# A fused decoder kernel: order of the perceptron's first groups, and layout and loads of the attended values

## The diff under test

In the perceptron, VectorE makes the low parts of the first group's x before it centres the second group; W2's load moves behind the loads of tiles 4 to 7, and its high and low parts are made at the end of slot 1. The attention stage stores attended values and sums in arrays laid out by batch. The stage behind it loads the sums in two transfers (batch 0, then the rest) instead of 16 and the attended values of a group in one transfer instead of four; the output weights, the norm's weights and the gate's weights are requested from ScalarE's queue.

```diff
@@ -1444,9 +1444,9 @@
                 sp.dma_start(be1[:], D["l1_be1"]).then_inc(norm_in, 16)
                 for n in range(TILES):
                     if n == GT:
-                        for dst, src in ((b1, "b1"), (b2, "b2"), (g2, "g2"), (be2, "be2")):
+                        for dst, src in ((b2, "b2"), (b1, "b1"), (g2, "g2"), (be2, "be2")):
                             sp.dma_start(dst[:], D["l1_" + src]).then_inc(small_in, 16)
-                    if n == RR:
+                    if n == 2 * GT:
                         sp.dma_start(xb[:], D["l1_W2"]).then_inc(w2_in, 16)
                     if n >= RR:
                         sp.wait_ge(centred, n - RR + 1)
@@ -1535,7 +1535,7 @@
                     if valid(s):
                         for n in tiles(s):
                             high_x(n)
-                    if s == 0:
+                    if s == 1:
                         act.wait_ge(w2_in, 16)
                         act.copy(W["W2h"][:], xb[:]).then_inc(w2h_ready, 1)
 
@@ -1658,7 +1658,7 @@
                     for m8 in range(HC):
                         if valid(s - 1):
                             low_hidden(s - 1, m8)
-                        if valid(s + 1):
+                        if valid(s + 1) and s != 0:
                             if m8 < GT:
                                 centre(GT * (s + 1) + m8)
                             if 1 <= m8 <= GT:
@@ -1668,9 +1668,6 @@
                     if s == -1:
                         v.wait_ge(w1h_ready, 1)
                         v.tensor_tensor(W["W1l"][:], ff[:].rearrange("p (c x) d -> p c (x d)", c=KC), W["W1h"][:].bitcast(F32), ALU.subtract).then_inc(w1l_ready, 1)
-                    if s == 1:
-                        v.wait_ge(w2h_ready, 1)
-                        v.tensor_tensor(W["W2l"][:], xb[:], W["W2h"][:].bitcast(F32), ALU.subtract).then_inc(w2l_ready, 1)
                     for i in range(GT):
                         if valid(s):
                             low_x(GT * s + i)
@@ -1686,6 +1683,15 @@
                                 close_stats(GT * (s - 3) + i - 1)
                     if valid(s - 3):
                         close_stats(GT * (s - 3) + GT - 1)
+                    if s == 0:
+                        for n in tiles(1):
+                            centre(n)
+                            if n > GT:
+                                norm(n - 1)
+                        norm(2 * GT - 1)
+                    if s == 1:
+                        v.wait_ge(w2h_ready, 1)
+                        v.tensor_tensor(W["W2l"][:], xb[:], W["W2h"][:].bitcast(F32), ALU.subtract).then_inc(w2l_ready, 1)
                 v.wait_ge(stats_ready, TILES)
 
 
@@ -2009,9 +2015,9 @@
                     done(ao_ready, sp, 2 * n + f + 1)
                     cols = slice(HALF * f, HALF * (f + 1))
                     for h in range(4):
-                        sp.dma_start(D["AO"][bass.ds(n, 1), HD * h:HD * (h + 1), cols].rearrange("o r c -> (o r) c"),
+                        sp.dma_start(D["AO"][n % BATCH, n // BATCH, HD * h:HD * (h + 1), cols],
                                      ao[32 * h:32 * h + HD, f]).then_inc(stored[f], 16)
-                        sp.dma_start(D["SUM"][bass.ds(n, 1), h:h + 1, cols].rearrange("o r c -> (o r) c"),
+                        sp.dma_start(D["SUM"][n % BATCH, 4 * (n // BATCH) + h:4 * (n // BATCH) + h + 1, cols],
                                      ao[32 * h + HD:32 * h + HD + 1, f]).then_inc(stored[f], 16)
 
                 def body(t, k, r, now, old):
@@ -2328,7 +2334,8 @@
         turned = [ps(f"turned{k}", [P, DIM]) for k in range(2)]
         lp, lg = ps("logits_by_expert", [P, GC]), ps("logits", [P, TILES, EXPERTS])
 
-        small_in, wo_in, sums_in = sem("small_loaded"), sem("wo_loaded"), sem("sums_loaded")
+        small_in, wo_in = sem("small_loaded"), sem("wo_loaded")
+        sums_in = [sem(f"sums_loaded{k}") for k in range(2)]
         ao_in = [sem(f"attended_loaded{k}") for k in range(RING)]
         stored = [sem(f"stored{k}") for k in range(XS)]
         names = ("norm_bias_ready", "weights_split", "inverted", "spread", "scaled", "made", "normed", "x2_ready", "x_ready", "squared",
@@ -2346,30 +2353,24 @@
         with nc.Block() as block:
             @block.sync
             def _(sp):
-                for q in range(QUADS):
-                    for h in range(4):
-                        head = 4 * q + h
-                        sp.dma_start(inv[INV_ROWS * head:INV_ROWS * (head + 1)],
-                                     D["SUM"][BATCH * q:BATCH * (q + 1), h, :].rearrange("b (t k) -> t b k", k=P)).then_inc(sums_in, 16)
-                sp.dma_start(wo[:], D["r_wo"]).then_inc(wo_in, 16)
+                def load_sums(b, c):
+                    sp.dma_start(inv[:, b:c], D["SUM"][b:c].rearrange("b h (t k) -> (h t) b k", k=P)).then_inc(sums_in[min(b, 1)], 16)
 
                 def load(g):
                     b, f = divmod(g, 2)
                     if g >= RING:
                         sp.wait_ge(made, GT * (g - RING + 1))
-                    for q in range(QUADS):
-                        half = slice((q % 2) * 64, (q % 2) * 64 + 64)
-                        sp.dma_start(ao[half, g % RING, q // 2], D["AO"][BATCH * q + b, :, GC * f:GC * (f + 1)])\
-                          .then_inc(ao_in[g % RING], 16)
+                    sp.dma_start(ao[:, g % RING], D["AO"][b, :, :, GC * f:GC * (f + 1)].rearrange("(c q) r s -> (q r) c s", c=KC))\
+                      .then_inc(ao_in[g % RING], 16)
 
                 def store(n):
                     sp.wait_ge(high_ready, 2 * n + 2)
                     sp.wait_ge(low_ready, 2 * n + 2)
                     sp.dma_start(D["XT"][n], xs[:, n % XS].bitcast(F32).rearrange("p s c t -> p (s c) t")).then_inc(stored[n % XS], 16)
 
+                load_sums(0, 1)
                 load(0)
-                sp.dma_start(graw[:], D["r_gate"]).then_inc(small_in, 16)
-                sp.dma_start(n2[:], D["r_n2"]).then_inc(small_in, 16)
+                load_sums(1, BATCH)
                 for g in range(1, RING):
                     load(g)
                 for n in range(TILES):
@@ -2481,6 +2482,9 @@
                     act.wait_ge(logits_made, g + 1)
                     act.copy(lt[:, GT * g:GT * g + GT], lp[0:EXPERTS].rearrange("p (i t) -> p i t", i=GT)).then_inc(logits_copied, 1)
 
+                act.dma_start(wo[:], D["r_wo"]).then_inc(wo_in, 16)
+                act.dma_start(n2[:], D["r_n2"]).then_inc(small_in, 16)
+                act.dma_start(graw[:], D["r_gate"]).then_inc(small_in, 16)
                 act.wait_ge(nb_ready, 1)
                 for n in range(3):
                     normalise(n)
@@ -2519,7 +2523,7 @@
             def _(v):
 
                 def scale(g):
-                    v.wait_ge(ao_in[g % RING], 64 * (g // RING) + 64)
+                    v.wait_ge(ao_in[g % RING], 16 * (g // RING) + 16)
                     for h in range(KC):
                         v.wait_ge(spread, KC * g + h + 1)
                         v.tensor_tensor(ao[:, g % RING, h], ao[:, g % RING, h], wide[h][:], ALU.mult).then_inc(scaled, 1)
@@ -2548,8 +2552,8 @@
                 for h in range(KC):
                     rows = G["EYE"][:, 64 * h:64 * h + 64].rearrange("p (h t o) -> p t h o", t=INV_ROWS, o=1)
                     v.tensor_copy(pick[:, h], bc(rows, [P, INV_ROWS, 8, HD])).then_inc(picked, 1)
-                v.wait_ge(sums_in, 16 * HEADS)
                 for b in range(BATCH):
+                    v.wait_ge(sums_in[min(b, 1)], 16)
                     v.reciprocal(inv[:, b], inv[:, b]).then_inc(inverted, 1)
                     if b == 0:
                         v.wait_ge(small_in, 32)
@@ -2932,8 +2936,8 @@
     D["y"] = nc.dram_tensor("y", (BATCH * SEQ, DIM), F32, kind="ExternalOutput").ap()
     D["R"] = nc.dram_tensor("residual", (BATCH * SEQ, DIM), F32, kind="Internal").ap()
     D["QKV"] = nc.dram_tensor("qkv", (QUADS, TILES, P, 2 * P), F32, kind="Internal").ap()
-    D["AO"] = nc.dram_tensor("attended", (QUADS * BATCH, 4 * HD, SEQ), F32, kind="Internal").ap()
-    D["SUM"] = nc.dram_tensor("sums", (QUADS * BATCH, 4, SEQ), F32, kind="Internal").ap()
+    D["AO"] = nc.dram_tensor("attended", (BATCH, QUADS, 4 * HD, SEQ), F32, kind="Internal").ap()
+    D["SUM"] = nc.dram_tensor("sums", (BATCH, HEADS, SEQ), F32, kind="Internal").ap()
     D["XT"] = nc.dram_tensor("xf_turned", (TILES, P, 2 * KC, P), F32, kind="Internal").ap()
     program(nc, D)
     r = run_bass_kernel_spmd(nc, [{f"in_{n}": a for n, a in A.items()}], core_ids=[0])
```

## The computation

```python
x1 = _layer_norm(x + mha_out, g1, be1)
ff = jax.nn.relu(x1 @ W1 + b1) @ W2 + b2
return _layer_norm(x1 + ff, g2, be2)
...
# self attention: 16 heads of 16 features, causal softmax
o = softmax(q @ k.T) @ v        # the kernel keeps the unscaled sum and the row sums
x = x + o @ wo.T                # attended values divided by their row sums, projected
h = _rms(x, n2_w)               # then the logits of the gate and the experts
```

## Where the time went without the edit

| | us |
|---|---|
| median of 3 runs (lowest, highest) | 2629.16 (2622.38, 2632.42) |
| time of the profiled execution | 2621.28 |
| its span | 2619.6 |
| TensorE busy | 2114.1 (81%) |
| VectorE busy | 1766.3 (67%) |
| ScalarE busy | 1171.1 (45%) |
| mean granted TensorE clock | 0.913 |

### One profiled run, no edit

One profiled execution on the slowest core, in us unless ns is written; L12 is line 12 of the kernel. 1 busy time (PEld: TensorE's weight loads), 2 busy tenths in 40 slices (PEclk: granted clock), 3 DMA queues, 4 the chain that ended last, 5 costly groups with the idle time before them and its releaser, 6 DMA issues. The chain is left out here.

```text
span 2619.6 us, 39018 instructions
## 1 busy us (share of the span) xinstructions
PE 2114.1 (81%) x13674; PEld 1587.1 (61%) x13674; DVE 1766.3 (67%) x3031; ACT 1171.1 (45%) x2326; POOL 587.8 (22%) x674
## 2 busy tenths in 40 slices
PE   4799925554888499946499999999665999999997
PEld 2599814333555279935355555554444888888886
DVE  5577679986677668669778888886365444555443
ACT  2466426441755155325147777777563222222221
POOL 3555400000533124323413333331010000000000
PEclk9899958776999799979779999999877999999999
DMA  3000010000000200013401111110233000000001
GB/s 127 9 1 1 1 51 1 0 1 25 1 21 23 73 25 17 1 65 136 131 11 42 42 42 42 42 34 19 72 137 131 17 6 12 17 18 17 18 1 65
DMA packets 105502, 97.66 MB, mean 37 GB/s; under 512 B 8416, under 2 KB 92128, under 8 KB 104800
## 3 DMA queue, kind: packets, MB, share of 16 engines
q1 hardware_dynamic: 104320, 92.67, 11.4%
q10 hardware_dynamic: 992, 2.49, 0.3%
HBM read 57.00 MB, written 38.01 MB: 36 GB/s over the span
## 5 line engine op out<-in xcount | busy, mean ns | idle before, releaser
L2239 DVE TENSOR_REDUCE attention_negmax<-attention_psum_a 128x2 f32<-128x1024 f32 (+3 forms) x384 | 355.2, 953 | 72.4 <-PE attention_psum_a L2145 41.9
L2275 ACT ACTIVATE attention_weights<-attention_psum_b 128x512 f32<-128x512 f32 (+3 forms) x768 | 322.8, 498 | 125.2 <-PE attention_psum_b L2171 122.3
L2744 ACT ACTIVATE moe_hf<-moe_psum_hidden 128x512 f32<-128x512 f32 x176 | 104.6, 600 | 315.7 <-PE moe_psum_hidden L114 304.8
L2171 PE MATMUL attention_psum_b<-attention_qT,attention_kT 64*128 64x512 f32 (+3 forms) x768 | 209.1, 411 | 6.0 <-ACT attention_weights L2275 3.0
L2139 PE MATMUL attention_psum_a<-attention_kT,attention_qT 64*128 64x512 f32 (+3 forms) x768 | 177.8, 407 | 11.0 <-DVE attention_negmax L2239 6.9
L2171 PEld LDWEIGHTS attention_psum_b<-attention_qT,attention_kT 64*128 64x128 f32 x768 | 103.2, 186 | 117.1 <-ACT attention_weights L2275 91.9
L2084 POOL TENSOR_SCALAR_AFFINE_SELECT attention_weights<-attention_weights 128x512 f32<-128x512 f32 x128 | 81.5, 637 | 382.0 <-ACT attention_weights L2275 382.0
L2185 PE MATMUL attention_psum_pv<-attention_weights,attention_v_in 128*32 128x512 f32 (+3 forms) x1536 | 162.8, 503 | 1.0 <-POOL attention_weights L2084 0.9
L2781 DVE CAST moe_A_high<-moe_hf 128x512 fp32r<-128x512 f32 x128 | 54.6, 426 | 130.6 <-ACT moe_hf L2744 130.4
L2139 PEld LDWEIGHTS attention_psum_a<-attention_kT,attention_qT 64*128 64x128 f32 x768 | 91.1, 191 | 57.9 <-DVE attention_negmax L2239 17.6
L2763 DVE SCALAR_TENSOR_TENSOR X<-moe_psum_out,WT,X 128x192 f32 x128 | 53.4, 417 | 83.5 <-PE moe_psum_out L114 83.5
(11 more groups left out here) (450 smaller groups left out, 6696.5 us busy)
## 6 DMA issues: line engine op xcount, KB each, us to landing
qkv<-qkv_out SPq DMA_DIRECT2D x32, 512.0 KB, 2.9
attention_qk_in<-qkv SPq DMA_DIRECT2D x16, 512.0 KB, 4.0
attention_v_in<-qkv SPq DMA_DIRECT2D x16, 512.0 KB, 4.1
xf_turned<-after_xs SPq DMA_DIRECT2D x32, 256.0 KB, 2.0
moe_xs<-xf_turned SPq DMA_DIRECT2D x8, 1024.0 KB, 6.3
X<-in_x SPq DMA_DIRECT2D x4, 1024.0 KB, 12.2
residual<-cross_l_out SPq DMA_DIRECT2D x32, 128.0 KB, 1.7
mlp_r<-residual SPq DMA_DIRECT2D x32, 128.0 KB, 2.0
```

The source lines that it names most:

```text
L2171: pe.matmul(bank[:, 0:cols.stop - cols.start], kT[q, k, h // 2, j * P:(j + 1) * P], qT[q, k, h // 2, cols], start=True, stop=True).then_in ...
L2239: v.tensor_reduce(nm[:, f, i, 2 * p:2 * p + 2], ring_a[x % 2][:, :, 0:n_cols], AX.X, ALU.max, negate=True)\
L2275: act.activation(pt[:, x % PT, h, lo:HALF], ring_b[(k + y) % 3][:, 0:HALF - lo], ACT.Exp).then_inc(b_read.sem, 1)
L2744: act.activation(hf[:, j % 2], hid[u % RING][:], ACT.Gelu).then_inc(act_read.sem, 1)
```

## Timing with the edit

Faster: a run takes 0.6% less time than it did.

| | before | after |
|---|---|---|
| median of 20 runs each, us | 2625.5 | 2609.6 |
| lowest, highest | 2615.24, 2632.42 | 2602.17, 2615.45 |
| profiled execution: time, span | 2621.28, 2619.6 | 2606.14, 2604.4 |
| mean granted TensorE clock | 0.913 | 0.915 |

The ratio of after to before is 0.994, with a 95% interval of 0.9928 to 0.9951: 15.9 us faster by the medians (12.9 to 18.9 us by the interval). The baseline of 20 runs lies 3.7 us under the three runs that stood at the head of this document. Of the 19 later runs of the kernel before that the first experiments are compared with, one took 2760.71 us at a mean clock of 0.789; it was a slow run and is left out of the ratios.

What follows compares the result with a forecast made beforehand. Both touched stages were taken as bound by their start-up followed by a saturated engine. Savings of 10.0 + 4.5 = 14.5 us of 2629.2 (0.55%) gave 2614 us, range 2603 to 2624.

Steps and rivals of the forecast that it cites:

- First term: Perceptron start: with x's low parts made before the second group's centring, the first hidden product begins 7.7 us earlier.
- Second term: Perceptron: W2's low part goes behind the second group's low parts, into time in which VectorE waited, saving 2.3 us.
- VectorE has room, so nothing is lost later: Perceptron from 945 us on: TensorE is busy 55.00 of 55.00 us, so the start-up saving of 10.0 us stays.
- Third term: Stage behind attention: one transfer of sums instead of sixteen ends the first scaling near 1869.4 instead of 1873.9, 4.5 us.
- The rival of a stage held up by its loads: Behind attention: slow stores or late 512 KB transfers delay all eight groups 3 us each, 24 us; 2643 us, chance 0.03.
- said not to be touched: Expert stage: the forecast left it, like attention, out of the change's effect and gave it no gain.

Runs made afterwards that it cites:

- the first experiments: Against the kernel before, 10 runs each: only the perceptron changes, 2619.55 us; only the layout, transfers and ScalarE's requests, 2621.18 us; before 2627.18 us.
- the second part alone: Layout by batch, merged transfers and ScalarE's requests put on the kernel before, perceptron unchanged: 2621.18 us against 2627.18 us, ratio 0.998.

## Afterwards

### Why the prediction held, and where its terms were off

**Main cause.** The kernel became 15.9 us faster (ratio 0.994, 0.9928 to 0.9951) since two start-ups became shorter. The perceptron's stage became 10.2 us shorter; with its part of the change alone it was 10.3 us shorter. The stage behind attention came to its first projection product 3.7 us earlier and was 3.3 us shorter as a whole; with the sums loaded in two transfers and the rest of the stage as before, the product came 3.7 us earlier too (8.8 us behind the stage's start against 12.5).

**First term, 7.7 us for making the low parts of the first group's x before the second group is centred.** It was right. The prediction put the first hidden product 2.5 us behind the end of W1's low part. It came 2.49 us behind it, where it had been 10.25, so 7.8 us were won. Counted from W1's high part it is 7.4 us (18.8 to 11.4), as the low part itself came 0.4 us later, which it does from trace to trace (6.2 to 6.7 us behind the high part in all eight). With this order alone, and W2's load left where it was, the product came 11.4 us behind the high part too. Moving only W2's load gave 1.6 us by the same count. The late tiles 4 to 7 were a wait that hurt mostly because VectorE stood in it with ready work behind.

**Second term, 2.3 us for W2's low part.** Measured 2.8 us (33.0 to 30.2 us between the first hidden product and the first projection), in a stretch that took 33.0 to 34.0 us in the four traces with the old perceptron. From TensorE's first transposes of the second group, with little work until its hidden products, it took 7.0 us before and 4.4 us after, which is the 2.3 us and a little more. The rest goes with TensorE's clock. Behind the 7.0 us the granted clock was 0.50 (1.2 GHz) and the first hidden product took 0.79 us. Behind the 4.4 us it was still 1.00 (2.4 GHz), the product took 0.50 us, and the clock fell only 0.6 us later, for 3.4 us instead of 6.8. From that product to the first projection it took 12.8 instead of 13.3 us. That a shorter pause also saves part of a slow stretch was left out of the sum.

**"VectorE has room, so nothing is lost later."** This held. TensorE was busy for 55.00 of 55.00 us after the start in both kernels, and the 10.1 us won at the first projection were still 10.2 us at the stage's end.

**Third term, 4.5 us for the sums.** Measured 3.7 us. The step that was mis-sized is the landing: the sums were put at 2.5 us behind the issue, and the reciprocal began 3.0 us after the stage's start, as the transfer took 3.1 us. With the whole second part and the perceptron as before, the reciprocal began at 2.4 us and the gain was 4.4 us. The prediction also left out a wait. It followed the first scaling through the reciprocal and TensorE's spread alone, but before the change VectorE waited 3.07 us for the norm's weights just ahead of that scaling. The term came out near its size since the same sixteen loads stood ahead of these weights, and the two waits ended less than 1 us apart; this part is luck. With the sums left in sixteen transfers, and the single transfer for a group and ScalarE's requests in place, the norm's weights landed early but the projection stood at 12.4 us, for the spread was left. With the sums in two and the three requests left on SyncE, the norm's weights landed 7.0 us behind the start and set the scaling. Two things changed at once with the sums: fewer issues ahead of the reciprocal (one of 0.36 us for 5.43 us), and a reciprocal that needs one batch instead of all four. No run takes them apart; that the reciprocal began 1.4 us behind the last of the sixteen issues says that most of its delay was the issuing. The Trainium skill, "DMA: Bandwidth & Descriptors", section "Issuing engines are not separate DMA queues", says that starting transfers from several engines saves only the sequencer's time for starting them; these traces agree, as ScalarE's requests and the single transfer together brought 0.1 us at the projection while the sixteen issues stood.

**The rival of a stage held up by its loads** (3 us for each group) did not come. From the first to the last projection product it took 56.2 us both before and after. In the other six traces it took 57.8 to 58.5 us, but the loads do not decide it: three of these have this stage as before the change (58.0 to 58.1 us). What the six share is the clock. Where the projection began, it stood at 0.50 for another 3.2 to 4.7 us, and the two kernels with 56.2 us began it at 1.00. The longest body, 58.5 us with the second part alone, has the longest slow stretch (the row gives its length, the busy time of TensorE, weight loads, VectorE, ScalarE and GpSimd, the granted clock, the share of the DMA engines and GB/s):

```profile
1876.10:1880.70 4.60, 4.60 (x18) 4.60 (x18) 3.29 (x6) 1.89 (x6) 0.00 (x0) 0.50 0.22 81
```

Half of 4.7 us is about the 2.3 us by which it exceeds 56.2. So the merged loads neither held up nor sped up the body.

**What the sum did not have.** The experts' stage, which was said not to be touched, was 2.0 us shorter in the profiled executions. Its code is the same in all eight traces, and its length lies between 639.0 and 642.0 us in them, so 2.0 us is within what it varies by. 0.5 us of it is the wait for its first values (42.77 to 42.31 us). The rest is the time until TensorE's clock rose. TensorE before, start and length of the products:

```profile
1993.70 0.79 PE L112 MATMUL moe_psum_hidden<-moe_xs,e_up_high 128*128 128x512 f32 x1 [42.77 <-DMA moe_xs<-xf_turned]
...
1998.98 0.63 PE L112 MATMUL moe_psum_hidden<-moe_xs,e_up_high 128*128 128x512 f32 x1
...
1999.77 0.40 PE L114 MATMUL moe_psum_hidden<-moe_xs,e_up_low 128*128 128x512 f32 x1
```

and after:

```profile
1980.14 0.79 PE L112 MATMUL moe_psum_hidden<-moe_xs,e_up_high 128*128 128x512 f32 x1 [42.31 <-DMA moe_xs<-xf_turned]
...
1982.44 0.63 PE L114 MATMUL moe_psum_hidden<-moe_xs,e_up_low 128*128 128x512 f32 x1
...
1983.27 0.40 PE L113 MATMUL moe_psum_hidden<-moe_xs,e_up_high 128*128 128x512 f32 x1
```

The products of 0.63 us stand where the granted clock is 0.50 (1.2 GHz), those of 0.40 us where it is 1.00 (2.4 GHz). The clock rose 6.1 us behind the first product before, 3.1 us after, which is 3.0 us of half speed less, or 1.5 us. The same delay was 4.9 us with the perceptron's part alone, 3.9 us with the second part alone and 5.2 to 5.7 us in the other four, so it isn't tied to the change. The Trainium skill, "TensorE: Matmul & The Clock Gate", section "What's actually happening", says that the number of slow products at a start varies from run to run of the same kernel. These traces agree in kind, with 3.1 to 6.1 us for one and the same stage, though each kernel was traced only once. The medians' 15.9 us against the 13.5 us of the two changed stages (10.2 and 3.3) leave 2.4 us. The 13.5 us lie inside the interval of 12.9 to 18.9 us, so the rest can't be told from noise.

**The predicted time of 2614 us** was counted from a baseline of 2629.2 us, which 20 runs put at 2625.5, and lies 4.4 us above the measured 2609.6. The forecast difference of 14.5 us was within 1.4 us of the measured one. The two start-ups give nearly that sum, 10.2 and 3.7 us: the second term was 0.5 us too small and the third 0.8 us too large. That these two errors nearly cancel is luck. The 2 us that the whole times show above the two start-ups were not forecast.

### What to carry to other kernels

An engine that takes its work in program order should, at a start-up, first take what the bottleneck waits for, even where the other work's data is nearly there: reordering alone gave 7.4 us at the start, fetching that data sooner alone 1.6 us. Count the issues that stand ahead of the first transfers that are needed, and list everything that the first instruction waits for, not only the longest chain. Sixteen issues of 0.34 us each held up two such waits here; with two transfers in their place the head of the stage was 3.7 us shorter, while merging the loads of later groups gave nothing. Before two stage lengths are compared, look at the granted clock at their start. To judge changes of half a per cent, compare stage lengths between marks in the traces: whole times of single runs moved by more than the change.

### What the runs showed of the hardware

VectorE's centring of a 128x256 tile, which reads two tensors from the on-chip memory, took 0.94 us while GpSimd added two such tensors, and 0.47 us without it. The Trainium skill, "SBUF — State Buffer", section "Who interferes with whom", says that a VectorE instruction with two such inputs contends with a GpSimd instruction that reads this memory; the trace with only W2's load moved, from which these two times are, agrees.

The last 30 us of self attention differ in speed from trace to trace. From the first product with the attention weights to the last copy of attended values it took 513.8 us before and after, 514.0 us with the sums in two, 518.0 us with the order alone, and 521.3 or 521.4 us in the other four kernels, though the products are the same in all. Stretches of 10 us of the kernel before, near the end of attention (length, busy time of TensorE, weight loads, VectorE, ScalarE and GpSimd, granted clock, share of the DMA engines, GB/s):

```profile
1832.00:1842.00 10.00, 9.30 (x54) 3.13 (x55) 0.00 (x0) 7.10 (x19) 1.27 (x2) 0.81 0.10 21
1842.00:1852.00 10.00, 8.77 (x50) 2.84 (x46) 0.00 (x0) 8.01 (x19) 1.27 (x2) 1.00 0.04 9
```

and the answering ones with the change in the perceptron alone:

```profile
1822.00:1832.00 10.00, 9.74 (x43) 3.81 (x39) 0.00 (x0) 6.31 (x15) 0.71 (x2) 0.50 0.07 17
1832.00:1842.00 10.00, 9.48 (x32) 3.02 (x35) 0.00 (x0) 6.08 (x13) 0.28 (x1) 0.50 0.03 8
```

In the second the granted clock lay at 0.50 (1.2 GHz) over both stretches, and TensorE got through 43 and 32 products in 10 us, where it got through 54 and 50. The length of the low stretch sorts all eight traces: 6.8 us in the three with 513.8 to 514.0 us, 23.9 us with the order alone (518.0), 30.7 us in the four with 521.3 or 521.4. What decides it was not tried. The 7.5 us are half of what this change gives, and whole times follow the mean clock. Of 18 later runs of the kernel before, those with 0.908 or 0.909 took 2627.1 to 2630.3 us and those with 0.913 to 0.916 took 2617.5 to 2622.1 us. Ten of them had 0.908 or 0.909, and none of the 20 runs after the change had under 0.910, so the share of such executions can carry a part of the 15.9 us; the clocks of the 20 runs of before are not on record, so how much is open.

The issue behind the first sums' transfer took 1.61 us on SyncE after the change, 0.42 us with the change's second part alone, and 1.58 us with only the sums in two transfers. What makes it long was not tried.
